# Down product in 11 full pieces, zero-padded repeat of C, and a new order of the pieces in a fused FFN, state-space, FFN kernel

## The diff under test

The hidden halves lie side by side without padding (1,408 columns, 11 pieces of 128). The first six pieces hold the high half and, in the upper 64 rows of the sixth, the first 64 low values. They are multiplied by the high and by the low part of the weights; the upper 64 rows of the sixth piece meet the weights of their own hidden units in the high part, and zeros in the low part. The other five pieces hold the rest of the low half and meet `wd_off`, the high part of the weights shifted by 64 rows, which three transfers fill once at the start. That is 17 products of 128 rows for a tile instead of 18. The product that repeats C reads 128 rows instead of 48, the added ones of `pick_row` being zero. Each of the five lists has a new order; that of TensorE, VectorE and SyncE is shown, and the lists of ScalarE and GpSimd are changed in the same manner.

```diff
     "PE": """
-    S.c0 S.k0 S.k1 A.gu0 S.w0 S.w1 S.e0 S.e1 S.w2 A.gu1 A.gu2 S.w3 S.c1 S.p0 S.p1 S.w4 S.w5 A.gu3 S.w6 S.w7 S.p2
-    S.c2 A.gu4 A.gu5 S.c3 S.w8 S.p3 S.p4 S.w9 A.gu6 S.p5 S.c4 S.p6 A.gu7 C.gu0 S.w10 S.w11 S.p7 S.c5 S.p8 S.p9
-    S.w12 C.gu1 A.dn0 S.w13 C.gu2 S.c6 S.w14 S.w15 C.gu3 S.p10 A.dn1 C.gu4 S.w16 S.w17 S.p11 A.dn2 S.p12 C.gu5
-    S.c7 A.dn3 S.c8 S.p13 C.gu6 S.w18 C.gu7 S.c9 S.p14 S.w19 S.w20 S.p15 S.p16 S.p17 C.dn0 S.w21 S.w22 C.dn1
-    S.w23 S.c10 R.xt0 S.w24 S.w25 R.rb0 S.c11 S.p18 S.p19 R.bt0 S.p20 S.w26 S.c12 S.p21 S.w27 S.p22 S.p23 R.z0
-    S.w28 S.w29 S.c13 C.dn2 S.w30 S.c14 S.p24 S.p25 S.p26 S.p27 S.w31 S.c15 S.p28 C.dn3 S.p29 S.p30 S.p31
+    S.c0 S.k0 S.k1 A.gu0 S.w0 S.w1 A.gu1 S.w2 A.gu2 S.e0 S.w3 S.c1 S.e1 S.w4 A.gu3 S.w5 S.p0 S.p1 S.p2 S.c2 A.gu4
+    A.gu5 S.w6 S.p3 S.c3 S.w7 S.p4 S.p5 S.w8 S.w9 S.p6 A.gu6 S.c4 S.w10 A.gu7 C.gu0 S.w11 C.gu1 S.c5 S.p7 S.w12 S.p8
+    S.p9 A.dn0 C.gu2 S.w13 S.c6 S.w14 C.gu3 C.gu4 S.w15 A.dn1 S.w16 S.p10 S.p11 S.p12 S.p13 C.gu5 S.c7 A.dn2 S.w17
+    S.w18 C.gu6 S.c8 C.gu7 S.p14 A.dn3 S.c9 S.w19 S.p15 S.w20 S.w21 S.p16 S.p17 C.dn0 S.c10 S.w22 S.w23 S.p18 S.p19
+    R.xt0 S.w24 S.w25 S.c11 R.rb0 S.p20 S.p21 S.c12 R.bt0 C.dn1 S.w26 S.w27 S.c13 S.p22 S.w28 S.p23 S.w29 S.p24
+    S.p25 R.z0 S.p26 S.c14 C.dn2 S.w30 S.w31 S.p27 S.p28 S.c15 S.p29 C.dn3 S.p30 S.p31
     """,
...
     "DVE": """
-    S.k0 S.k1 S.g0 S.g1 S.p0 A.hid0 S.p1 C.xa0 C.xa1 A.hid1 C.xs0 A.am0 S.g2 A.hid2 S.g3 S.p2 S.g4 S.p3 C.xm0
-    S.g5 C.xm1 S.g6 A.hid3 A.am1 A.qs0 A.hid4 S.p4 S.p5 S.g7 A.hid5 C.qy0 C.qy1 A.qm0 A.qm1 S.p6 S.p7 S.g8 S.g9
-    A.hid6 S.p8 S.p9 A.hid7 A.am2 A.am3 A.qs1 A.qv0 S.g10 S.g11 C.hid0 S.p10 S.p11 A.qm2 A.qm3 S.g12 A.qv1
-    C.hid1 S.g13 C.am0 A.res0 A.qv2 C.hid2 S.p12 S.g14 S.g15 C.hid3 C.am1 A.res1 S.p13 C.qs0 A.qv3 S.g16 S.g17
-    C.qm0 C.hid4 A.res2 C.qm1 C.hid5 S.p14 S.p15 C.am2 C.qv0 A.res3 C.hid6 S.p16 S.p17 S.g18 C.hid7 C.qv1 C.am3
-    C.qs1 S.g19 S.g20 C.res0 S.p18 S.p19 C.qm2 S.g21 S.g22 C.res1 S.g23 S.p20 S.p21 S.g24 S.g25 N.xa0 N.xa1
-    S.p22 S.p23 R.tb0 N.xs0 C.qm3 C.qv2 R.sc0 R.cb0 S.p24 S.g26 S.g27 S.p25 S.g28 S.p26 S.p27 C.qv3 N.xm0 N.xm1
-    C.res2 S.g29 S.p28 S.p29 S.g30 S.g31 N.qy0 S.p30 S.p31 C.res3 R.dt0 N.qy1 S.y0
+    S.k0 S.k1 A.hid0 S.g0 S.g1 S.p0 A.hid1 S.p1 S.g2 C.xa0 C.xa1 A.am0 A.hid2 C.xs0 S.p2 S.g3 S.g4 C.xm0 S.p3 S.g5
+    A.hid3 C.xm1 A.am1 S.p4 A.hid4 S.p5 A.qs0 C.qy0 S.g6 S.g7 A.qm0 S.p6 S.p7 A.hid5 S.g8 S.g9 S.p8 A.hid6 A.qm1
+    A.am2 A.qv0 A.hid7 S.p9 S.g10 A.am3 C.hid0 A.qs1 S.g11 C.hid1 S.p10 S.p11 S.g12 C.qy1 C.am0 A.qm2 A.qm3 A.qv1
+    C.hid2 S.g13 S.g14 C.hid3 A.qv2 A.res0 C.am1 S.p12 C.qs0 S.p13 A.res1 S.g15 C.hid4 A.qv3 S.g16 C.qm0 S.p14 C.qm1
+    S.p15 A.res2 C.hid5 S.g17 C.am2 C.hid6 C.qv0 S.p16 S.p17 C.hid7 S.g18 A.res3 C.am3 S.g19 C.qs1 S.g20 S.p18 S.p19
+    S.g21 S.p20 S.g22 S.g23 C.qv1 S.p21 C.res0 C.qm2 S.g24 S.p22 S.p23 S.g25 N.xa0 N.xa1 S.p24 S.p25 N.xs0 R.tb0
+    C.qv2 C.qm3 S.g26 S.g27 C.res1 R.cb0 S.g28 R.sc0 S.p26 S.p27 N.xm0 C.qv3 S.g29 S.p28 S.p29 N.xm1 C.res2 S.g30
+    S.g31 N.qy0 S.p30 S.p31 R.dt0 C.res3 N.qy1 S.y0
     """,
...
     "SP": """
-    S.keep0 C.tx0 C.tx1 A.ht0 A.ht1 A.ht2 A.ht3 N.load0 C.ht0 C.ht1 C.ht2 C.ht3 N.tx0 N.tx1 C.store0
+    S.keep0 C.tx0 A.ht0 C.tx1 A.ht1 A.ht2 A.ht3 C.ht0 N.load0 C.ht1 C.ht2 C.ht3 N.tx0 N.tx1 C.store0
     """,
...
-    FP = FC * P
+    HC = 2 * F // P
+    MIX = F // P
+    SHIFT = F % P
...
+        wd_off = sb("wd_off", [P, HC - FC, DM], F16)
...
-        is_row = sb("is_row", [KC, N])
-        pick_row = sb("pick_row", [KC, N, P], F16)
+        is_row = sb("is_row", [P, N])
+        pick_row = sb("pick_row", [P, N, P], F16)
...
-        qh = sb("qh", [P, T, 2, FP], F16)
+        qh = sb("qh", [P, T, 2 * F], F16)
         qxT = sb("qxT", [P, T // 2, 8, P], F16)
-        qhT = sb("qhT", [P, 2, 2 * FC, P], F16)
+        qhT = sb("qhT", [P, 2, HC, P], F16)
...
-                sp.dma_start_transpose(qhT[:, t % 2], qh[:, t].rearrange("p a f -> p (a f)")
+                sp.dma_start_transpose(qhT[:, t % 2], qh[:, t]
...
+            sp.wait_ge(w_hi.sem, w_hi.at(0, cuts_until(len(units))))
+            sp.dma_start(wd_off[0:SHIFT], wd[SHIFT:P, 0:MIX, 0, :]).then_inc(wd_moved.sem, 16)
+            sp.dma_start(wd_off[SHIFT:P], wd[0:SHIFT, 1:FC, 0, :]).then_inc(wd_moved.sem, 16)
+            sp.dma_start(wd[SHIFT:P, MIX, 0, :], wd[0:SHIFT, 0, 0, :]).then_inc(wd_moved.sem, 16)
...
-            g.memset(qh[:], 0.0).then_inc(pool_const.sem, 1)
...
-                g.tensor_tensor(qh[:, t, 1, 0:F].rearrange("p (b i) -> p b i", i=BLOCK),
+                g.tensor_tensor(qh[:, t, F:2 * F].rearrange("p (b i) -> p b i", i=BLOCK),
...
-                v.tensor_tensor(by_block(qh[:, t, 0, 0:F], HB), by_block(grid[:, t % 2], HB),
+                v.tensor_tensor(by_block(qh[:, t, 0:F], HB), by_block(grid[:, t % 2], HB),
...
+                if first(q) and t == 0:
+                    pe.wait_ge(wd_moved.sem, 3 * 16)
+
                 for c in range(FC):
-                    k = min(P, F - c * P)
-                    for hp, wp in PARTS:
-                        begin, end = (c, hp, wp) == (0, 0, 0), (c, hp) == (FC - 1, 1)
-                        last = te.matmul(dn_ps[:], qhT[0:k, t % 2, hp * FC + c, :], wd[0:k, c, wp, :], start=begin,
-                                         stop=end)
+                    for wp in range(2):
+                        te.matmul(dn_ps[:], qhT[:, t % 2, c, :], wd[:, c, wp, :], start=(c, wp) == (0, 0), stop=False)
+                for c in range(FC, HC):
+                    last = te.matmul(dn_ps[:], qhT[:, t % 2, c, :], wd_off[:, c - FC, :], start=False, stop=c == HC - 1)
                 last.then_inc(dn_ready.sem, 1)
 
             def transpose_s(seq):
...
-                te.matmul(rep_ps[:], pick_row[:, n, :], C_parts[0:KC, seq % 2, :], start=True, stop=True).then_inc(rep_full.sem, 1)
+                te.matmul(rep_ps[:], pick_row[:, n, :], C_parts[:, seq % 2, :], start=True, stop=True).then_inc(rep_full.sem, 1)
```

More of the change, by code:

```diff
@@ L45 @@
+    C.qv2 C.qm3 S.g26 S.g27 C.res1 R.cb0 S.g28 R.sc0 S.p26 S.p27 N.xm0 C.qv3 S.g29 S.p28 S.p29 N.xm1 C.res2 S.g30
+    S.g31 N.qy0 S.p30 S.p31 R.dt0 C.res3 N.qy1 S.y0
     """,
     "ACT": """
-    S.b0 S.b1 S.b2 S.d0 S.d1 C.sq0 S.d2 A.gu0 C.ln0 A.gu1 A.gu2 S.d3 S.b3 S.d4 S.d5 S.d6 C.ax0 C.ax1 S.d7 S.d8
-    A.gu3 A.gu4 S.b4 S.b5 A.gu5 A.ah0 A.sh0 A.ah1 S.d9 S.d10 A.gu6 A.gu7 S.b6 S.b7 C.gu0 A.sh1 S.d11 S.d12 S.d13
-    S.d14 A.ah2 A.ah3 S.d15 C.gu1 C.gu2 S.b8 C.gu3 S.d16 S.d17 S.d18 C.sh0 S.d19 C.gu4 C.ah0 S.b9 C.ah1 C.gu5
@@ L50 @@
-    S.b10 S.b11 S.b12 C.gu6 R.sq0 C.gu7 S.d20 S.d21 S.d22 N.sm0 S.d23 C.ah2 R.ln0 N.sq0 S.d24 S.d25 C.sh1 R.xt0
-    N.ln0 S.b13 R.rb0 S.d26 C.ah3 S.d27 R.ch0 S.b14 S.b15 S.d28 S.d29 S.d30 N.ax0 N.ax1 S.d31 R.z0 R.xh0
+    S.b0 S.b1 S.b2 S.d0 S.d1 S.d2 A.gu0 C.sq0 A.gu1 S.b3 C.ln0 A.gu2 S.d3 S.d4 S.d5 S.d6 C.ax0 S.d7 A.gu3 C.ax1 S.b4
+    A.gu4 S.b5 A.gu5 S.d8 S.d9 A.ah0 A.sh0 S.d10 S.d11 A.ah1 S.b6 A.gu6 A.gu7 S.b7 C.gu0 S.b8 C.gu1 S.d12 S.d13
+    S.d14 A.ah2 A.sh1 A.ah3 C.gu2 S.b9 C.gu3 S.b10 C.gu4 S.d15 S.d16 S.d17 S.d18 S.d19 C.ah0 C.ah1 C.sh0 C.gu5 C.gu6
@@ L52 @@
+    S.b11 S.b12 C.gu7 S.d20 S.d21 S.d22 R.sq0 S.d23 N.sm0 R.ln0 N.sq0 C.ah2 S.d24 S.d25 C.sh1 R.xt0 S.d26 N.ln0
+    C.ah3 R.rb0 S.b13 S.d27 S.d28 S.b14 R.ch0 N.ax0 S.d29 R.xh0 S.b15 N.ax1 S.d30 S.d31 R.z0
     """,
     "POOL": """
-    S.bl0 C.mn0 S.bl1 S.bl2 C.ln0 S.bl3 S.bl4 S.bl5 C.xv0 C.xv1 S.bl6 C.mx0 S.bl7 C.mx1 A.mv0 A.mv1 A.sl0 A.mh0
-    A.mh1 A.qp0 A.sl1 A.mv2 A.mv3 A.qp1 A.mh2 A.mh3 A.qp2 S.bl8 S.bl9 A.qp3 C.sl0 C.mv0 C.mv1 C.mh0 C.mh1 R.mn0
-    S.bl10 C.qp0 C.qp1 R.ln0 S.bl11 C.mv2 N.mn0 S.bl12 S.bl13 C.mh2 N.ln0 C.sl1 S.bl14 S.bl15 C.mv3 C.qp2 C.mh3
@@ L57 @@
-    N.xv0 N.xv1 C.qp3 N.mx0 N.mx1 R.xl0
+    S.bl0 S.bl1 S.bl2 S.bl3 C.mn0 C.ln0 S.bl4 C.xv0 C.xv1 S.bl5 C.mx0 C.mx1 A.mv0 A.mv1 A.sl0 A.mh0 S.bl6 A.qp0
+    S.bl7 A.mh1 S.bl8 A.mv2 A.mv3 A.sl1 A.qp1 A.mh2 A.qp2 A.mh3 C.mv0 C.mv1 A.qp3 S.bl9 C.mh0 C.sl0 C.qp0 C.mh1
+    R.mn0 S.bl10 S.bl11 S.bl12 R.ln0 N.mn0 S.bl13 C.mv2 C.qp1 N.ln0 C.sl1 C.mv3 S.bl14 C.mh2 C.qp2 N.xv0 N.xv1
+    S.bl15 C.mh3 C.qp3 N.mx0 R.xl0 N.mx1
     """,
     "SP": """
-    S.keep0 C.tx0 C.tx1 A.ht0 A.ht1 A.ht2 A.ht3 N.load0 C.ht0 C.ht1 C.ht2 C.ht3 N.tx0 N.tx1 C.store0
+    S.keep0 C.tx0 A.ht0 C.tx1 A.ht1 A.ht2 A.ht3 C.ht0 N.load0 C.ht1 C.ht2 C.ht3 N.tx0 N.tx1 C.store0
@@ L125, in macaron_program @@
     assert DM == 2 * P and L == 512 and F % WR == 0 and FH <= 512 and T == 4 and R == 64 and N == 16
+    assert 2 * F == HC * P and SHIFT == P // 2 and FC == MIX + 1
     ctx = ExitStack()
@@ L259, in macaron_program @@
         w_lo = count("w_lo")
+        wd_moved = count("wd_moved")
         x_loaded = count("x_loaded", 16)
@@ L364, in _ @@
                          ).then_inc(bc_in.sem, 16)
-            sp.wait_ge(pool_const.sem, 13)
+            sp.wait_ge(pool_const.sem, 12)
             W_groups = W_in.rearrange("(g p) n -> p g n", p=P)
@@ L459, in _ @@
```

(12 more changed lines are left out.)

## The program it belongs to

```python
def fp4_quant_dequant(x):            # blocks of 16 along the last dim
    xb = x.reshape(shape[:-1] + (shape[-1] // BLOCK, BLOCK))
    scale = jnp.maximum(jnp.max(jnp.abs(xb), -1, keepdims=True) / 6.0, 1e-12)
    xn = xb / scale
    q = _GRID[jnp.searchsorted(_MID, jnp.abs(xn))] * jnp.sign(xn) * scale
    return q.reshape(shape)

def fp4_linear(x, w):
    return jnp.einsum('bsk,nk->bsn', fp4_quant_dequant(x), fp4_quant_dequant(w))

def ffn(x):                          # 256 -> 704 -> 256
    h = silu(fp4_linear(x, w_gate)) * fp4_linear(x, w_up)
    return fp4_linear(h, w_down)

def attn(x):                         # selective scan, N = 16 states, R = 64
    BC = x @ W_in + b_in
    Bm, Cm = BC[..., :N], BC[..., N:]
    dt = clip(softplus((x @ W_dt1 + b_dt1) @ W_dt2 + b_dt2), 1e-07, 1e6)
    tmp = A * dt[..., None]
    A_bar = exp(tmp)
    B_barX = expm1(tmp) / tmp * dt[..., None] * Bm[:, :, None, :] * x[..., None]
    h = scan(h_prev * A_bar + B_barX)            # along the 512 steps
    return sum(h * Cm[:, :, None, :], -1) + D * x

x = x + 0.5 * ffn(layernorm(x))      # x: 32 x 512 x 256
x = x + attn(layernorm(x))
x = x + 0.5 * ffn(layernorm(x))
```

## Where the time went without the edit

| what | before |
|---|---|
| time, median of 3 (lowest, highest) | 3732.95 us (3718.72, 3735.81) |
| span of the profiled execution | 3706.0 us |
| VectorE busy | 3390.0 us (91%) |
| TensorE busy | 3274.1 us (88%) |
| ScalarE busy | 2998.1 us (81%) |
| GpSimd busy | 2873.9 us (78%) |
| mean granted TensorE clock | 0.972 of full |
| DMA queue with the transposes | 24.6% of 16 engines' span |
| from issue to landing of a qh transpose | 3.7 us |

### One profiled run, no edit

One profiled execution on the slowest core, in us unless ns is written; L12 is line 12 of the kernel. 1 busy time (PEld: TensorE's weight loads), 2 busy tenths in 40 slices (PEclk: granted clock), 3 DMA queues, 4 the chain that ended last, 5 costly groups with the idle time before them and its releaser, 6 DMA issues. The chain is left out here.

```text
span 3706.0 us, 79630 instructions
## 1 busy us (share of the span) xinstructions
PE 3274.1 (88%) x28716; PEld 2342.0 (63%) x28716; DVE 3390.0 (91%) x5419; ACT 2998.1 (81%) x6314; POOL 2873.9 (78%) x2489
## 2 busy tenths in 40 slices
PE   0589999999999999999999999999999999999984
PEld 0266666666666666666666666666666666666663
DVE  5499999999999999999999999999999999999984
ACT  1388888888888988888888888888888888888872
POOL 2458878888878878887888888878888888888854
PEclk9799999999999999999999999999999999999997
DMA  2112322222222222222222223222322222232212
GB/s 37 26 32 50 61 48 55 54 64 48 54 58 51 55 54 64 42 60 49 51 57 61 50 52 64 50 49 56 64 43 60 54 53 54 57 64 45 51 35 43
DMA packets 583023, 192.07 MB, mean 52 GB/s; under 512 B 544039, under 2 KB 578280, under 8 KB 582632
## 3 DMA queue, kind: packets, MB, share of 16 engines
q1 hardware_dynamic: 582632, 186.98, 24.6%
HBM read 19.16 MB, written 16.78 MB: 10 GB/s over the span
## 5 line engine op out<-in xcount | busy, mean ns | idle before, releaser
L788 DVE TENSOR_TENSOR_SCAN state<-w_ps,decay 128x512 f32<-128x512 f32 x1024 | 1208.8, 1205 | 51.7 <-PE w_ps L1311 50.0
L1237 PE MATMUL gu_ps<-wgu,qxT 128*128 128x352 f16 x6144 | 1025.0, 318 | 104.2 <-ACT gate L1056 55.5
L1311 PE MATMUL w_ps<-bdif,x_parts 128*128 128x129 f16 (+1 forms) x12288 | 846.0, 221 | 97.1 <-DVE state L788 89.2
L1311 PEld LDWEIGHTS w_ps<-bdif,x_parts 128*128 128x128 f16 x12288 | 749.5, 98 | 219.6 <-issue 175.0
L1237 PEld LDWEIGHTS gu_ps<-wgu,qxT 128*128 128x128 f16 x6144 | 574.1, 99 | 476.8 <-ACT gate L1056 70.7
L1123 ACT ACTIVATE decay<-dt,A_sb 128x512 f32<-128x512 f32 x1024 | 686.2, 711 | 62.9 <-DVE state L788 45.6
L798 DVE SCALAR_TENSOR_TENSOR c_state<-state,inv_A,rep_ps 128x512 f32<-128x512 f32 x1024 | 720.9, 734 | 6.6 <-issue 2.6
L495 POOL TENSOR_TENSOR bdif<-dif,B_lo 128x516 f16<-128x516 f16 x512 | 534.7, 1058 | 158.8 <-PE w_ps L1311 158.4
L1251 PE MATMUL dn_ps<-wd,qhT 128*128 128x256 f16 (+1 forms) x4608 | 588.9, 278 | 65.9 <-DMA qhT<-qh 64.4
L1331 PE MATMUL y_ps<-ident,c_state 128*128 128x128 f32 x4352 | 621.4, 279 | 14.5 <-DVE c_state L798 14.4
L1111 ACT ACTIVATE bdif<-dif,B_tok 128x129 f16<-128x129 f16 x2048 | 628.9, 393 | 0.0
(11 more groups left out here) (161 smaller groups left out, 3786.0 us busy)
## 6 DMA issues: line engine op xcount, KB each, us to landing
x_in<-in_L_attn_x SPq DMA_DIRECT2D x32, 512.0 KB, 3.8
x_s<-x_a SPq DMA_DIRECT2D x32, 512.0 KB, 3.8
out<-x_out SPq DMA_DIRECT2D x32, 512.0 KB, 3.2
qhT<-qh SPq DMA_TRANSPOSE x256, 3.7
qxT<-qx SPq DMA_TRANSPOSE x128, 3.1
hid<-in_L_ffn_w_gate SPq DMA_DIRECT2D x1, 704.0 KB
bdif<-in_L_ffn_w_up SPq DMA_DIRECT2D x1, 704.0 KB
val<-in_L_ffn_w_down SPq DMA_DIRECT2D x1, 704.0 KB, 13.1
```

What stands on the lines that cost most here:

```text
L788: v.tensor_tensor_scan(state[:, n % 2, gi, :], w_ps[:, gi, :], decay[:, n % 2, gi, :], 0.0, ALU.add, ALU.mult).then_inc(state_ready.sem, 1)
L1237: last = te.matmul(gu_ps[:, m, 0:FH], qxT[:, t // 2, 4 * (t % 2) + xp * G + c], wgu[:, c, wp, a:a + FH], start=begin, stop=end)
L1311: last = te.matmul(w_ps[:, gi, t * P:t * P + wide], x_parts[:, seq % 2, xp, t, gi * P:(gi + 1) * P], bdif[:, n % NB, t, bp, 0:wide], start ...
```

## Measured

Change in run time: +7.8%.

The changed kernel takes 4019.39 us (median of 4, 4014.92 to 4023.65), the kernel before 3729.95 us (median of 4, 3718.72 to 3735.81): a ratio of 1.0781, with an interval of 1.0741 to 1.0821. It is slower by 7.8 per cent, where 3695 us had been forecast. Ratios with an interval are formed from the fast executions alone, those within 1.5 per cent of the kernel's fastest; medians are of all.

What follows compares the result with a forecast made beforehand. VectorE was taken as the bound, TensorE close behind. Half of 1.0 us of products, 0.3 us from transposes and 0.4 us from clock and order make 1.2 us a sequence, 38 us over some 32: 3733 to 3695 us, range 3650 to 3755.

Steps and rivals of the forecast that it cites:

- VectorE's own work stays as it is: On VectorE, the engine taken as the bound: the change leaves its own work as before, so no time is put down.
- some 5 had been counted: VectorE's waits in the steady part of the kernel before: worth some 5 us of a sequence of about 108.7 us.
- The way in which it might be slower: New order makes VectorE wait for TensorE or GpSimd's halves in new places: 1.2 us a sequence net, 3770 us; slower 0.19.
- One product of 18 less, 0.12 us a pass: TensorE's down passes: one of 18 products dropped saves 0.12 us a pass, 1.0 us a sequence over eight passes.
- Transposes of 11 pieces, 0.3 us a sequence: Transposes of qh before down passes: 11 pieces instead of 12 land earlier and save 0.3 us a sequence.
- The repeat of C with 128 rows instead of 48 costs the same: TensorE's padded repeat of C: takes as many columns as before, so it should cost the same.
- A better clock, from fuller products and less waiting: TensorE's clock: more busy rows, no 64-row products and less waiting may keep it up; 0.4 us a sequence, order included.
- Half of TensorE's saving reaches the end: Down-pass products: half of the 1.0 us a sequence that TensorE saves is counted as a gain in time.

## Afterwards

### Why the prediction was wrong

**The main cause.** The new order of the pieces makes many of VectorE's multiplies, clamps, scalings and casts from SBUF to SBUF start in the middle of a GpSimd instruction, and each of these waits for the running one to end. The multiply of qh took 1438 ns in the mean for 944, the clamp of x_magic 890 for 331, the cast of B_tok 1213 for 195; VectorE's busy time rose from 3390.0 to 3763.8 us with the same 5,419 instructions, and VectorE sets the pace (94% busy). Two kernels show that it is the order: the old products under the new lists took 4036.57 us, the new products under the old lists 3724.57 us, against 4019.39 us for both together and 3720 to 3731 us for neither. A third shows that it is the wait for the running GpSimd instruction: with those instructions cut in halves, and no list or dependence changed, the time fell to 3856.19 us. So does the place where the long ones end: 172 multiplies of qh above 0.98 us each ended 743 to 752 ns after the GpSimd instruction that was running when they started. The halves gave back 163 of the 289 us; that the rest has the same cause is read from the trace, where VectorE's lengthened instructions still hold 320 us above their shortest lengths, beside 106 us in the kernel before.

The Trainium skill has this rule: SBUF — State Buffer, section "Who interferes with whom", says that VectorE in a two-port mode contends with GpSimd, that whichever is issued first holds the shared pair of ports for its whole instruction, and that the other is fully blocked and not slowed; its section "SBUF: two separate sides" adds VectorE instructions with two SBUF inputs, against a GpSimd instruction that reads SBUF. By that rule each of these instructions would have had to be placed against GpSimd's list before the order was priced. The trace agrees: waits that end with the GpSimd instruction (0.42 us became 1.21 and 1.27), groups with two SBUF inputs (multiplies) and some with one (clamps, scalings, casts) that are hit, scans with one input in PSUM (1205 ns in both kernels) and reductions (876 and 870 ns) that are not, and the other direction, where GpSimd's subtraction takes 2.05 us instead of 1.52 when VectorE's multiply has come first.

**The step that failed: "VectorE's own work stays as it is".** The forecast of 3695 us put nothing down for it. The prediction counted what VectorE waits for and took the length of its instructions as given. The count and the shapes did stay; the lengths depend on when they start. The profile of before held the sign of it: 89 multiplies of qh beside an idle GpSimd took 882 ns in the mean, 167 beside a busy one 977, with single ones up to 2201 ns. The old order kept such waits, taken as the time of these instructions above their shortest lengths, to 106 us in all; the new one has 504 us. The growth of 398 us is 12.4 us for each of 32 sequences, and the time from one sequence to the next rose from 108.7 to 119.2 us. A small misreading beside it changes nothing: VectorE's idle time before was 5.7 us a sequence (104.5 us in 2,000), where some 5 had been counted.

**The way in which it might be slower.** The prediction named the new order as the danger, but as waits of VectorE for TensorE or for GpSimd's results, 1.2 us a sequence net. VectorE's wait for the gate and up products of TensorE did grow, from 24.9 to 42.3 us in 2,000 us of trace, but its waits for all other engines' results together fell, from 89 to 61 us with that one counted in. The direction of the risk was right, its mechanism and its size (1.2 for 10.5 us a sequence) were not; a wait inside an instruction is not in the table of waits.

**One product of 18 less, 0.12 us a pass.** Right in sign, too small: a down pass went from 2.23 to 2.02 us in the median of all 256, so 0.21 us, or 1.7 us a sequence. The starts show why. Products of a pass start 109 ns apart in both kernels, but in the kernel before the first one of 64 rows starts 205 ns after the last one of 128 (medians). The change from 128 to 64 rows cost about as much again as the product that was dropped.

**Transposes of 11 pieces, 0.3 us a sequence.** They land in 3.5 us for 3.7, but that did not shorten the waits for them. With the new products and the old order the wait before a down pass of the second FFN was again 2.07 us, and TensorE's waits for transposed activations before down passes came to 27.6 us in 2,000, for 19.4 before.

**The repeat of C with 128 rows instead of 48 costs the same.** Wrong, to the good. One product shows 390 ns in the mean in both kernels, but these lengths overlap, and the starts tell the cost: the next product starts 216 ns after it instead of 317, and it starts 109 ns instead of 205 after a product of the scan's output (medians). That is 0.2 us for each of 16 in a sequence, some 3 us of TensorE's time and more than the down passes gave. The forecast had no term for it, and it did not reach the time either.

**A better clock, from fuller products and less waiting.** Wrong: the mean granted clock fell to 0.959 with the new products alone and to 0.936 with the new lists as well, from 0.972. At 1590 to 1610 us it was 0.74 and 0.75, that is, at the lower level of 1.2 GHz for about half of the time. TensorE had been idle for 3.12 us until 1595.27, waiting for VectorE, and the 12 products of a gate and up piece at 1601.31 took 3.70 us where 1.95 is usual; VectorE waited 3.01 us behind them, once in a sequence. Here TensorE waited for a slower VectorE and then ran slower itself. VectorE's idle time fell in sum all the same; what a full clock would give back was not tried.

**Half of TensorE's saving reaches the end.** Not seen even without the order: with the new products alone TensorE was busy 102.4 us less, and the time was 0.9977 of before with an interval that holds 1. In one profiled execution of each kernel, what VectorE no longer waited (8.6 us in 2,000) it spent in longer instructions (8.7 us). Over all executions the lower clock stands beside it: at the same mean clock of 0.969 the new products with the old order took 3691 us and the kernel before 3716 to 3722 us, and the new products ran at 0.952 to 0.969 where the kernel before had 0.961 to 0.971. What lowers the clock stays open.

What stays open: which of the five lists does the harm. The lists hang together: with the old list on VectorE, on GpSimd, on both or on TensorE, and new ones elsewhere, the engines would wait for each other without end, so none of these mixtures can be timed; no other was run. Moving one scan shows that this one long wait is not the cause by itself: the move cut one multiply from 2.20 to 1.07 us and left the time at 4015.16 us beside 4018.60.

### What to carry to other kernels

Before a change of order is priced by waits, split the busiest engine's instructions by whether its neighbour was at work when they started: if the same shape has two lengths, its busy time is not a constant, and an order is worth what it does to the overlaps. Here the multiplies, clamps and casts of VectorE from SBUF to SBUF belong where GpSimd is idle or about to end, and scans, products that read PSUM, and reductions beside GpSimd's long ones. Do not mend one collision and expect its price back; cut GpSimd's long instructions, or measure whole orders on the chip.

### What the runs showed of the hardware

- A blocked VectorE instruction is shown as busy: 128x512 multiplies of 0.42 us stood at 1.21 and 1.27 us, a 128x64 cast of 0.195 us at 1.213 us in the mean. It ended a fixed time after the GpSimd instruction that had been running: 743 to 752 ns for the 128x704 multiply, 274 to 283 for the 128x512, 46 to 54 for the cast. A busier engine with an unchanged count was the only sign on the page.
- More, shorter GpSimd instructions can be the faster choice: 1,952 more of them and 324.6 us more GpSimd time bought 163 us, because the wait of the engine that sets the pace got shorter.
- A change between products of 128 rows and of fewer cost TensorE about 0.1 us each way. The first product of 64 rows in a down pass started 205 ns after its neighbour where 109 is usual; the repeat of C with 48 rows started 96 ns later behind a product of the scan's output, and held up the next one by 101 ns more, than with 128 rows. The lengths of the single products did not show it.
- A TensorE that saved 102.4 us of busy time was granted less clock, not more: 0.959 for 0.972 in the profiled executions, 0.952 to 0.969 in ten for 0.961 to 0.971 in thirteen. Between executions of one kernel the longer times went with the lower clocks: 3690.65 us at 0.969 and 3743.11 us at 0.953.
